# Router scores of a mixture-of-experts stage made with the tokens passing, and layer-norm statistics written in place

## The diff under test

The router's product swaps its sides. Before, each tile of 128 tokens was the weight and the gate's 16 columns passed. Now the gate, padded with zeros to 32 columns, is the weight, and a tile's 128 tokens pass; the four tiles go to four groups of 32 columns of the array and so to 32 partitions each of one PSUM tile. ScalarE's Exp then takes 128x128 elements instead of 128x64, and VectorE turns the result in squares of 32 so that tokens lie on partitions again, in another order than before. With this order the weights for DRAM lie in rows of 128 tokens. Apart from that, `bn_aggr` writes straight into `mv` in each of the three stages that measure, and the copy from `agg` is dropped, so that a sample's addition has three steps instead of four; waits on that counter are renumbered.

```diff
-ADD_STEPS = 4
+ADD_STEPS = 3
...
-    elif step == 2:
+    else:
         dve.wait_ge(s_st, ADD_STEPS * n + 2)
         for t in range(tiles):
-            last = dve.bn_aggr(c.agg[:, t, :], c.stat[:, t, :])
-    else:
-        dve.wait_ge(s_st, ADD_STEPS * n + 3)
-        last = dve.tensor_copy(c.mv[:, n * tiles:(n + 1) * tiles, :], c.agg[:, 0:tiles, :])
+            last = dve.bn_aggr(c.mv[:, n * tiles + t, :], c.stat[:, t, :])
     last.then_inc(s_st, 1)
...
-                   gT=(D, E))
+                   gT=(D, 32))
...
-        s = [sb(f's{k}', [P, T4, E]) for k in range(2)]
+        raw = sb('raw', [P, P])
+        s = [sb(f's{k}', [P, T4, SQ]) for k in range(2)]
...
-        by_expert = nc.dram_tensor('b_by_expert', (E, T4, P // SQ, SQ), F32, kind='Internal').ap()
+        by_expert = nc.dram_tensor('b_by_expert', (E, T4, P), F32, kind='Internal').ap()
...
-                for j in range(P // SQ):
-                    sp.dma_start(by_expert[:, :, j, :], cwT[SQ * j:SQ * j + E, :, :]).then_inc(s_cd, 16)
-                sp.wait_ge(s_cd, 16 * P // SQ * (n + 1))
+                for t in range(T4):
+                    sp.dma_start(by_expert[:, t, :], cwT[SQ * t:SQ * t + E, :, :].rearrange('e j r -> e (j r)')).then_inc(s_cd, 16)
+                sp.wait_ge(s_cd, 16 * T4 * (n + 1))
...
             for t in range(T4):
-                last = pe.matmul(pR[:, t * E:(t + 1) * E], hT[n % 3][:, t * P:(t + 1) * P], gT[:, :], start=True, stop=True)
+                last = pe.matmul(pR[SQ * t:SQ * (t + 1), 0:P], gT[:, :], hT[n % 3][:, t * P:(t + 1) * P], start=True, stop=True)
             last.then_inc(s_lg, 1)
...
         def dve_scores(dve, n):
             base = RSTEPS * n
+            of = s[n % 2][:, :, 0:E]
             dve.wait_ge(s_ex, n + 1)
-            dve.tensor_scalar(s[n % 2][:, :, :], s[n % 2][:, :, :], 1.0, None, ALU.add).then_inc(s_rt, 1)
+            if n >= 2:
+                dve.wait_ge(s_rt, RSTEPS * (n - 2) + 26)
+            dve.transpose(s[n % 2][:, :, :].rearrange('p t e -> p (t e)'), raw[:, :]).then_inc(s_eT, 1)
+            dve.wait_ge(s_eT, n + 1)
+            dve.tensor_scalar(of, of, 1.0, None, ALU.add).then_inc(s_rt, 1)
...
-                    dve_measure(dve, n - 1, 3)
...
         def act_exp(act, n):
             act.wait_ge(s_lg, n + 1)
-            if n >= 2:
-                act.wait_ge(s_rt, RSTEPS * (n - 2) + 26)
-            act.activation(s[n % 2][:, :, :].rearrange('p t e -> p (t e)'), pR[:, 0:T4 * E], ACT.Exp, scale=-1.0).then_inc(s_ex, 1)
+            if n >= 1:
+                act.wait_ge(s_eT, n)
+            act.activation(raw[:, :], pR[:, 0:P], ACT.Exp, scale=-1.0).then_inc(s_ex, 1)
```

More of the change, by code:

```diff
@@ L388, in pe_project_qk @@
             elif n >= 3:
-                pe.wait_ge(s_st, 4 * n - 11)
+                pe.wait_ge(s_st, ADD_STEPS * (n - 3) + 1)
             else:
@@ L418, in pe_turn_q @@
             else:
-                pe.wait_ge(s_st, 4 * n - 7)
+                pe.wait_ge(s_st, ADD_STEPS * (n - 2) + 1)
             out = pW[QT_BANK[i]][:, :].bitcast(F16)
@@ L486, in pe_out_project @@
             else:
-                pe.wait_ge(s_st, 4 * n - 3)
+                pe.wait_ge(s_st, ADD_STEPS * (n - 1) + 1)
             for j in range(KW // P):
@@ L1000, in moe_turned @@
     blocks = moe_blocks(w, m)
-    return (w["gT"][:, :], E) if blocks is None else (blocks, blocks.shape[1])
+    return (w["gT"][:, 0:E], E) if blocks is None else (blocks, blocks.shape[1])
 def moe(nc, c, weights, ahead, halve, following, products):
@@ L1014, in sem @@
             return ctx.enter_context(nc.semaphore('b_' + name))
-        S2 = 2
+        S2, SQ = 2, 32
         RUNS = B // S2
@@ L1021, in moe @@
         RSTEPS = 30
-        SQ = 32
         HIGH, TAKEN = 3.0e38, -3.0e38
@@ L1049, in moe @@
         s_og, s_oT, s_st = (sem(x) for x in ('og', 'oT', 'st'))
-        s_pz, s_pk, s_pT, s_pd, s_pm = (sem(x) for x in ('pz', 'pk', 'pT', 'pd', 'pm'))
+        s_eT, s_gz, s_pz, s_pk, s_pT, s_pd, s_pm = (sem(x) for x in ('eT', 'gz', 'pz', 'pk', 'pT', 'pd', 'pm'))
         block = ctx.enter_context(nc.Block())
@@ L1060, in _ @@
                         sp.wait_ge(part, 2 * 16 * n)
-                for j in range(P // SQ):
-                    sp.dma_start(by_expert[:, :, j, :], cwT[SQ * j:SQ * j + E, :, :]).then_inc(s_cd, 16)
-                sp.wait_ge(s_cd, 16 * P // SQ * (n + 1))
+                for t in range(T4):
+                    sp.dma_start(by_expert[:, t, :], cwT[SQ * t:SQ * t + E, :, :].rearrange('e j r -> e (j r)')).then_inc(s_cd, 16)
+                sp.wait_ge(s_cd, 16 * T4 * (n + 1))
                 if n >= 2:
                     sp.wait_ge(s_a, RT * (n - 1))
-                rows = by_expert.rearrange('(k j y) t g r -> k y j (t g r)', k=2, y=2)
+                rows = by_expert.rearrange('(k j y) t i -> k y j (t i)', k=2, y=2)
                 for k in range(2):
@@ L1086, in pe_route @@
                 pe.wait_ge(s_ex, n)
+            else:
+                pe.wait_ge(s_gz, 1)
             for t in range(T4):
-                last = pe.matmul(pR[:, t * E:(t + 1) * E], hT[n % 3][:, t * P:(t + 1) * P], gT[:, :], start=True, stop=True)
+                last = pe.matmul(pR[SQ * t:SQ * (t + 1), 0:P], gT[:, :], hT[n % 3][:, t * P:(t + 1) * P], start=True, stop=True)
             last.then_inc(s_lg, 1)
@@ L1166, in dve_scores @@
             base = RSTEPS * n
+            of = s[n % 2][:, :, 0:E]
             dve.wait_ge(s_ex, n + 1)
-            dve.tensor_scalar(s[n % 2][:, :, :], s[n % 2][:, :, :], 1.0, None, ALU.add).then_inc(s_rt, 1)
+            if n >= 2:
[3 more added lines that the diff above has]
+            dve.tensor_scalar(of, of, 1.0, None, ALU.add).then_inc(s_rt, 1)
             dve.wait_ge(s_rt, base + 1)
-            dve.reciprocal(s[n % 2][:, :, :], s[n % 2][:, :, :]).then_inc(s_rt, 1)
+            dve.reciprocal(of, of).then_inc(s_rt, 1)
             dve.wait_ge(s_rt, base + 2)
-            dve.tensor_tensor(sc[:, :, 0:E], s[n % 2][:, :, :], bias[:, :].unsqueeze(1).broadcast_to((P, T4, E)), ALU.add).then_inc(s_rt, 1)
+            dve.tensor_tensor(sc[:, :, 0:E], of, bias[:, :].unsqueeze(1).broadcast_to((P, T4, E)), ALU.add).then_inc(s_rt, 1)
         def dve_groups(dve, n):
@@ L1221, in dve_weights @@
             dve.wait_ge(s_rt, base + 25)
-            dve.scalar_tensor_tensor(cw[:, :, :], rep[:, :, 0:E], TAKEN, s[n % 2][:, :, :], ALU.is_equal, ALU.mult).then_inc(s_rt, 1)
+            dve.scalar_tensor_tensor(cw[:, :, :], rep[:, :, 0:E], TAKEN, s[n % 2][:, :, 0:E], ALU.is_equal, ALU.mult).then_inc(s_rt, 1)
             dve.wait_ge(s_rt, base + 26)
@@ L1232, in dve_weights @@
             if n >= 1:
-                dve.wait_ge(s_cd, 16 * P // SQ * n)
+                dve.wait_ge(s_cd, 16 * T4 * n)
             dve.transpose(cwT[:, :, :].rearrange('p t r -> p (t r)'), cwp[:, :, :].rearrange('p t e -> p (t e)')).then_inc(s_cT, 1)
@@ L1293, in _ @@
                     dve_weigh(dve, n, 8)
-                if 0 <= n - 1 < RUNS:
-                    dve_measure(dve, n - 1, 3)
                 if 0 <= n + 2 < RUNS:
@@ L1379, in _ @@
         def _(gp):
+            gp.memset(gT[:, E:], 0.0).then_inc(s_gz, 1)
             gp.memset(products['wq'][:, :, :], 0.0).then_inc(s_pz, 1)
@@ L1721, in _ @@
                     dve_measure(dve, n - 2, 2)
-                    dve_measure(dve, n - 2, 3)
             dve.wait_ge(s_st, ADD_STEPS * B)
```

## The computation

```python
h = _layernorm(x) * (1 + ca) + sa
x = x + ga * attention(h)
h = _layernorm(x) * (1 + cb) + sb
x = x + gb * ffn(h)
```

```python
logits = x2 @ gate_w.T                      # (T, 128) @ (128, 16)
scores = sigmoid(logits)
sc = scores + bias_e
# the best 2 of 4 groups of experts, by the sum of their top 2; of these the top 4 experts
topk_w = scores at the chosen / their sum * 2.5
for each expert e:
    routed += combine[:, e] * (relu(x2 @ up_w[e].T) ** 2 @ down_w[e].T)
out = routed + relu(x2 @ shared_up.T) ** 2 @ shared_down.T
```

## The kernel as it stood

| | us |
|---|---|
| median of 3 runs | 2088.64 |
| the profiled execution's own time | 2088.71 |
| span in the profile | 2087.0 |
| TensorE busy in the span | 2011.9 (96%) |
| VectorE busy | 1642.2 (79%) |
| ScalarE busy | 1436.7 (69%) |
| GpSimd busy | 616.3 (30%) |
| TensorE busy from 1000 to 1250 us (experts) | 243.94 |
| VectorE busy there | 172.58 |
| ScalarE busy there | 177.73 |

### Its profile

How to read it: one execution, slowest core, us unless ns; L and a number is a source line. 1 busy time by engine, 2 the same in 40 slices (tenths; PEclk the granted TensorE clock), 3 DMA queues, 4 the chain that set the end, 5 groups by cost and what they waited for, 6 DMA issues and landing times. The chain is left out here.

```text
span 2087.0 us, 40191 instructions
## 1 busy us (share of the span) xinstructions
PE 2011.9 (96%) x14693; PEld 1351.3 (65%) x14693; DVE 1642.2 (79%) x3987; ACT 1436.7 (69%) x1936; POOL 616.3 (30%) x865
## 2 busy tenths in 40 slices
PE   5999999999999999997899999999999997999998
PEld 3777777777777777776444444777777773444443
DVE  5998888988889888874676675777777766999997
ACT  3877888777887778874677776566666664555554
POOL 2444544444444444542000000333333330000000
PEclk9999999999999999998999999999999998999999
DMA  2400000000000000002655453000000000000000
GB/s 87 113 14 21 21 22 20 13 22 21 21 22 11 22 21 21 22 11 63 127 123 118 104 107 82 1 2 2 2 2 2 2 2 1 11 16 11 16 16 16
DMA packets 55362, 69.38 MB, mean 33 GB/s; under 512 B 13008, under 2 KB 32640, under 8 KB 55168
## 3 DMA queue, kind: packets, MB, share of 16 engines
q1 hardware_dynamic: 55168, 66.82, 13.8%
HBM read 45.30 MB, written 4.72 MB: 24 GB/s over the span
## 5 line engine op out<-in xcount | busy, mean ns | idle before, releaser
L908 POOL TENSOR_SCALAR_AFFINE_SELECT pr<-pr 128x512 f32<-128x512 f32 x256 | 202.3, 813 | 370.5 <-ACT pr L831 370.5
L453 PE MATMUL a_pO<-va,pr 128*128 128x66 f32 x2048 | 303.3, 271 | 1.9 <-POOL pr L908 1.5
L453 PEld LDWEIGHTS a_pO<-va,pr 128*128 128x128 f32 x2048 | 272.5, 192 | 18.9 <-issue 15.4
L1735 ACT ACTIVATE c_pr<-c_pS 128x1536 f32<-128x1536 f32 x128 | 185.9, 1452 | 119.4 <-PE c_pS L1542 119.4
L1790 POOL TENSOR_SCALAR_AFFINE_SELECT c_pr<-c_pr 128x512 f32<-128x512 f32 x256 | 158.0, 641 | 261.6 <-DVE c_pr L1655 261.6
L797 ACT ACTIVATE sq<-a_pW 128x512 f32<-128x512 f32 x192 | 114.4, 597 | 147.8 <-PE a_pW L394 145.2
L825 ACT ACTIVATE th<-a_pS 128x1536 f32<-128x1536 f32 x128 | 185.9, 1452 | 30.1 <-PE a_pS L438 29.6
L454 PE MATMUL a_pO<-va,pr 128*128 128x66 f32 x1024 | 198.2, 275 | 0.0
L831 ACT ACTIVATE pr<-th 128x1536 f32<-128x1536 f32 x128 | 190.4, 1488 | 3.1
L438 PE MATMUL a_pS<-qs,k 128*128 128x512 f16 (+1 forms) x1024 | 187.3, 326 | 0.9 <-issue 0.9
L1655 DVE TENSOR_SCALAR c_pr<-c_pr 128x1536 f32<-128x1536 f32 x128 | 122.6, 958 | 76.9 <-ACT c_pr L1735 76.9
(11 more groups left out here) (246 smaller groups left out, 4415.2 us busy)
## 6 DMA issues: line engine op xcount, KB each, us to landing
b_cwB<-b_by_expert SPq DMA_DIRECT2D x64, 512.0 KB, 8.4
k<-k SPq DMA_DIRECT2D x64, 256.0 KB, 3.7
x<-in_L_attn_tokens_dram SPq DMA_DIRECT2D x8, 512.0 KB, 7.2
out_dram<-x SPq DMA_DIRECT2D x16, 256.0 KB, 2.3
d_h<-in_L_ffn_h_w_dram SPq DMA_DIRECT2D x2, 1024.0 KB, 7.1
b_by_expert<-b_cwT SPq DMA_DIRECT2D x64, 8.0 KB, 1.8
wmod<-in_L_wmod_dram SPq DMA_DIRECT2D x2, 384.0 KB, 3.6
d_w<-in_L_ffn_w_w_dram SPq DMA_DIRECT2D x3, 256.0 KB, 3.3
```

The lines of the kernel that those rows point to most:

```text
L453: pe.matmul(out, w[:, hh * N + t * P:hh * N + (t + 1) * P], v[:, 0, p, :], start=True, stop=t == 0)
L908: last = gp.affine_select(out=part, in_=part, compare_op=ALU.is_ge, fill=0.0, base=0, pattern=[[0, HPG], [1, P]], channel_multiplier=-1)
L1735: act.activation(pr[g][:, :, :], pS[:, :, 0:N + P], ACT.Exp, scale=float(1.0 / np.sqrt(np.float32(DQ)))).then_inc(s_ex, 1)
```

## A guess before measuring

TensorE was taken to bound the experts' stage. Saving 0.5 us per run in 14 of 16 runs gives 7 us, the first two routes perhaps another microsecond: 2080.7 us, range 2076.5 to 2085.0.

## Timing with the edit

The edit hardly moved the run time (-0.15%).

In 20 runs each on one chip the change took the kernel from 2089.3 to 2086.05 us, a ratio of 0.9985 (95% interval 0.9978 to 0.9992): 3.2 us less, where about 8 had been forecast (2080.7), and above the range of 2076.5 to 2085.0. The runs lay between 2082.46 and 2091.44 us, those of before between 2086.18 and 2093.4. The profiled execution took 2089.02 us, a span of 2087.3 us, so it is the third slowest of its kernel's twenty and looks no faster than the one before.

The account below looks back on a forecast made before the run.

Parts of the forecast that it names:

- TensorE sets the pace of the experts: Experts' stage: TensorE is busy 243.94 of 250 us, so savings there count in full, changes elsewhere only if late.
- Four products on column groups overlap almost fourfold: Router's products: overlap as in the second attention, where 3,072 columns take 1.44 us instead of 5.2.
- The route falls from 0.89 to 0.36 us: Router's products on TensorE, each run: about 0.89 us before, 0.36 by records after, taken as 0.5 us less per run.
- case against the change: Router: column groups do not overlap, route stays 0.86 us, tiling changes cost 0.15; about 2091 us; chance of slower 0.03.
- VectorE's turn of 0.31 us disappears in its idle time: Experts, each run: the added 128x128 turn is hidden, as VectorE idles 65.8 us before its weighing from 1050 to 1300 us.
- The dropped copy brings nothing: VectorE loses a 0.17 us copy in each of 80 steps; in idle time or off TensorE's path, so no gain.
- The start gives another microsecond: Start of the experts: the first two routes, with a shorter chain of 512-byte pieces to DRAM, may give another microsecond.
- The rest of the kernel stays as it is: Outside the experts: the attentions' copies are off TensorE's path, and changes off TensorE count only if late; no gain counted.

## Afterwards

### Why the prediction missed

The direction was right, and so was most of the mechanism: the router's product is the main cause of the gain. With the router changed alone the experts' stage took 318.4 us instead of 323.8, with everything changed 317.9, and with the statistics changed alone 323.7. The forecast was 8 us less. It failed in the size of the route's term and in one step about VectorE, so the stage gained 5.9 us. The first comparison then showed only 3.2, because outside the stage the kernel's time varies by more than that from one execution to the next.

- **TensorE sets the pace of the experts.** Right: what its stream lost per run, the stage lost.
- **Four products on column groups overlap almost fourfold.** Right. With the four products issued twice in every run, the second set cost 0.22 us, as one product of 128 columns does; the stage grew by 3.5 us.
- **The route falls from 0.89 to 0.36 us.** This term was mis-sized: it fell to 0.55. The 0.36 is only the distance from the route's start to the next line, and the prediction's sum has nothing for the lines on either side, although its case against the change had 0.15 us for them. Entering the column groups costs 0.09 us more at the product ahead, because their weights are no longer loaded under it, and the up product behind takes 0.10 us more than in the seamless stream. The second attention, from which the figure was read, has one entry and one exit for 32 records, the route for 8. The saving is 0.34 us per run instead of 0.5, about 2.2 us less over the 14 runs that the forecast counted.
- **VectorE's turn of 0.31 us disappears in its idle time.** Wrong. The idle 65.8 us were a sum over a stretch, and they lie ahead of the weighings early in a run. From the scores to the normalised tokens VectorE does not wait for another engine for 11 us, and the turn lies in it. The token transposes cost 0.09 us more per run, and a steady run got shorter by 0.28 us (18.96 to 18.68) where the route alone saved 0.34. With VectorE's normalising moved ahead of the routing weights the transposes were back at full pace, and a steady run took 18.62 us.
- **The dropped copy brings nothing.** Wrong for the experts once the turn is there: with the copy put back, a steady run took 18.75 us instead of 18.68 and the stage 0.5 us more. Without the new router, dropping it left the stage at 323.7 us. For the attentions the forecast was nothing as well, and that is open: with only the copy dropped the kernel took 3.4 us less (1.7 to 6.1), about half of which goes with a higher granted clock.
- **The start gives another microsecond.** It gave more. Up to the fourth route the change saves 2.1 us. The first two routes, at the lower clock (1.2 GHz), took 1.7 us each before and 0.6 after, together 2.3 us less, but 1.3 of it was given back at once in the up products behind them. The third route, at the full clock, brought 0.3. Another 0.85 us came behind the first weighing, where the lower clock was granted for 3.4 us instead of 6.8; it was 6.8 in all three profiles with the old router, and with the new one 3.4 in three and 6.8 in two, so part of this may be chance. The stage's 5.9 us are 2.1 at the start, 3.1 over twelve runs (0.26 each on average), and 0.6 at the end.
- **The rest of the kernel stays as it is.** The second attention took 434.5 us instead of 435.1, and from the MLP's first matmul to the end it was 345.2 in both. But the first attention took 964.2 and 965.9 us in two profiles of the kernel before, and 969.8 and 959.8 in two of the changed one. Two things in it vary. TensorE had the lower clock for 12.9 to 28.8 us of it, whichever kernel ran. And in 1 to 13 of 28 samples VectorE's normalising came late beside GpSimd, which costs 0.32 us each. The clock shows in the unprofiled runs too: the changed kernel, measured a second time, took 2078.1 to 2080.0 us in the runs with a mean granted clock of 0.987, 2082.9 to 2085.7 at 0.985, and 2087.1 and 2087.3 at 0.982 and 0.983.

So the main cause of the measured outcome is a gain of 5.9 us in the experts, 5.4 of it the router's, beside a first attention that varies by up to 10 us. The first comparison showed 3.2 us (1.7 to 4.6), a second one 7.3 us (5.0 to 9.4). Why these two lie so far apart is open. The clock alone does not explain it: at a mean granted clock of 0.985 the changed kernel took 2084.7 to 2089.0 us in the first comparison and 2082.9 to 2085.7 in the second. Samples with VectorE late could: 12 more of them are an estimated 3.8 us. They were 1, 3 and 5 in the three profiles that keep the copy and 1, 7, 8, 10 and 13 in the five that drop it, so the change may cause some of them, which no run here settles.

### What to carry to other kernels

A small product with tokens as weights pays for loading them; with the small matrix as the weight, on column groups, four such products cost what one does. But price the edges apart from the products: read the distance from the line ahead to the line behind, and take a figure from a place that enters the groups as often, for its number of products, as yours will. Before calling an added operation hidden, find out whether the engine idles between that operation and the next thing that the pacing engine waits for; idle time summed over a stretch doesn't say so.

### What the runs showed of the hardware

- Around a change between the whole array and its four column groups, weight loads did not run ahead: the load that had started 0.43 us ahead of its product started with it, and a block whose products are worth 0.22 us took 0.55.
- VectorE's normalising of two tiles took 0.73 or 1.05 us in the same place of the same kernel. It was 1.05 in the samples where GpSimd's first product started 0.094 to 0.106 us behind it, and 0.73 where the product started 0.105 to 0.123 us behind. The Trainium skill, SBUF — State Buffer, section SBUF: two separate sides, says that a GpSimd operation and a VectorE operation in a two-port mode share a port pair, which the one that starts first holds for its whole instruction while the other blocks. The trace agrees in kind: where VectorE's pair was 0.32 us longer, GpSimd's was 0.08 shorter. VectorE's record starts first in both forms, so the starts alone don't show which engine held the ports. No run here took GpSimd's work away to prove it, and none shows in which mode VectorE worked.
- At the start of the experts more than half of what the first two routes saved was given back at once. Their up products began 2.5 us earlier, and the first three took 5.38 us to the next line instead of 4.05. Two limits met there. The lower clock was granted until about 10.5 us behind the stage's first transpose, before and after, so all three products now ran at about 1.7 us each, where before only the first ones did and the rest took 0.86. And the token transposes behind them began 1.13 us after VectorE started to normalise the tokens, the same distance as in the stream, where TensorE waits for VectorE. With the route issued twice the clock rose early enough, the three products took 3.94 us, and TensorE then waited 1.00 us for the tokens. A higher clock alone would therefore have gained almost nothing there.
